# State planes kept on chip, a narrow class tile, and deeper buffers in the pass of scan and experts

**Profiler page.** The page is one execution under the profiler, slowest core; times in us unless marked ns, Lnnn a source line. Parts: engine busy times, 40 slices in busy tenths (PEclk is TensorE's granted clock), DMA queues, the critical chain, the costliest instruction groups (busy, mean ns, idle before and its releaser), DMA issues. The chain is left out here.

```text
span 2098.7 us, 36516 instructions
## 1 busy us (share of the span) xinstructions
PE 1885.3 (90%) x10746; PEld 1183.4 (56%) x10746; DVE 1490.7 (71%) x4148; ACT 940.6 (45%) x2120; POOL 982.0 (47%) x1658
## 2 busy tenths in 40 slices
PE   6997997999899999899997984888687899999997
PEld 5886773333788888577775331777564233333332
DVE  3334896777477776799995886566555988889881
ACT  1112664555122222444442443444342377777777
POOL 3554564555333333333332110576434766666662
PEclk9997999999899999999998996999898699999999
DMA  4331668875100000990002001367684044433420
GB/s 134 115 115 36 156 172 192 169 158 109 46 1 1 1 1 26 413 414 28 1 1 62 8 12 51 96 169 193 181 246 137 23 93 102 95 94 92 94 67 27
DMA packets 242419, 216.72 MB, mean 103 GB/s; under 512 B 117762, under 2 KB 216100, under 8 KB 242116
## 3 DMA queue, kind: packets, MB, share of 16 engines
q1 hardware_dynamic: 232596, 188.26, 33.2%
q0 software_dynamic: 9648, 26.36, 3.8%
HBM read 109.35 MB, written 104.82 MB: 102 GB/s over the span
## 5 line engine op out<-in xcount | busy, mean ns | idle before, releaser
L3035 DVE TENSOR_REDUCE attend_mx<-ps 128x1 f32<-128x512 f32 x512 | 320.2, 680 | 38.8 <-PE ps L2689 35.0
L2832 ACT ACTIVATE attend_w<-ps 128x512 f32<-128x512 f32 x512 | 280.2, 597 | 97.0 <-PE ps L2703 79.1
L2689 PE MATMUL ps<-keep_x,keep_o 96*128 96x512 bf16 x512 | 209.4, 414 | 7.7 <-DVE attend_mx L3035 6.0
L2703 PE MATMUL ps<-keep_o,keep_x 99*128 99x512 bf16 x512 | 191.6, 384 | 2.7 <-ACT attend_w L2832 2.7
L2689 PEld LDWEIGHTS ps<-keep_x,keep_o 96*128 96x128 bf16 x512 | 50.2, 99 | 193.7 <-DVE attend_mx L3035 145.4
L981 POOL TENSOR_TENSOR keep_early<-keep_early,first_causal 128x128 f32<-128x128 f32 x256 | 113.2, 458 | 86.7 <-ACT keep_early L949 85.7
L1003 DVE SCALAR_TENSOR_TENSOR keep_early<-ps,first_causal 128x512 f32<-128x512 f32 (+3 forms) x256 | 113.6, 484 | 48.1 <-PE ps L885 43.7
L949 ACT ACTIVATE keep_early<-ps 128x512 f32<-128x512 f32 (+3 forms) x256 | 98.6, 437 | 85.7 <-PE ps L885 85.5
L2721 PE MATMUL ps<-attend_w,keep_early 128*17 128x512 f32 x1024 | 135.5, 598 | 0.0
L1216 PE MATMUL ps<-mlp_zT,keep_early 128*128 128x128 f32 x1056 | 128.2, 280 | 8.0 <-ACT mlp_zT L1258 8.0
L1216 PEld LDWEIGHTS ps<-mlp_zT,keep_early 128*128 128x128 f32 x1056 | 121.9, 194 | 16.0 <-ACT mlp_zT L1258 16.0
(11 more groups left out here) (397 smaller groups left out, 4427.7 us busy)
## 6 DMA issues: line engine op xcount, KB each, us to landing
sorted<-keep_x SPq DMA_DIRECT2D x3, 14720.0 KB, 75.1
tok_xin<-in_xk SPq DMA_DIRECT2D x64, 256.0 KB, 2.6
qk_parts<-qkv_parts SPq DMA_DIRECT2D x33, 384.0 KB, 3.2
qk_parts<-moe_parts SPq DMA_DIRECT2D x33, 384.0 KB
keep_o<-qk_parts SPq DMA_DIRECT2D x16, 384.0 KB, 4.3
keep_x<-qk_parts SPq DMA_DIRECT2D x16, 384.0 KB, 5.6
moe_zs<-sorted SPq DMA_DIRECT2D x45, 128.0 KB, 2.9
sorted<-moe_zn POOLq DMA_DIRECT2D x42, 128.0 KB, 2.9
```

The costliest lines, as they stand in the source:

```text
L2689: nc.tensor.matmul(ps[:, MX + i % RING, :], qs[0:R, x.buf(0), h, t * P:(t + 1) * P], ks[0:R, x.buf(0), h, :], start=True, stop=True).then_ ...
L2703: nc.tensor.matmul(ps[:, SC + i % RING, :], ks[:, x.buf(2), HG * g + j, kt * P:(kt + 1) * P], qs[:, x.buf(2), HG * g + j, :], start=True, ...
L2832: nc.scalar.activation(w[:, j, kt % 2, :], ps[:, SC + (HG * k + j) % RING, :], ACT.Exp)\
L3035: nc.vector.tensor_reduce(mx[:, t, k:k + 1], ps[:, MX + (TB * k + t) % RING, :], AX, ALU.max)\
```

**Timings so far.**

| | before |
|---|---|
| time, median of 3 (lowest to highest) | 2097.51 us (2096.5 to 2102.67) |
| the profiled execution: time, span | 2100.46 us, 2098.7 us |
| mean granted TensorE clock | 0.946 |
| busy, share of the span: PE, VectorE, ScalarE, GpSimd | 90%, 71%, 45%, 47% |
| moved, mean rate | 216.72 MB, 103 GB/s |
| packets; of them under 512 B | 242,419; 117,762 |

**Computes.**

```python
h = tok(x)                                    # (8, 512, 256), then a class row ahead: (8, 513, 256)
h = h + first_attention(layernorm(h)); h = h + fp4_ffn(layernorm(h))
# state-space layer (_L1_attn_ref)
xz = x @ w_in.T + b_in; xc, z = split(xz); xc = silu(conv4(xc) + b_conv)
x_dbl = xc @ w_xproj.T; delta = softplus(xc @ w_dt.T + b_dt)
A = exp(-abs(x_dbl[..., :16]) * delta); Bx = x_dbl[..., 16:] * delta * xc[..., :16]
h_t = A_t * h_(t-1) + Bx_t                    # scan over 513 positions
out = pad(h) * z @ w_out.T                    # 16 states
# attention and experts (_L1_ffn_ref)
q, k, v = split(x @ W_qkv + b_qkv)            # 16 heads of 16
attn_out = softmax(q k.T / 4) v
top_g, top_i = top_k(softmax(x @ W_gate + b_gate), 2)
return attn_out + sum over the two of (x @ W_experts[e] + b_experts[e]) * gate
```

**Change tried.** The five planes are written from the state pass straight into the memory that the scan reads, each of its three products in its own transfer; only the first column still goes through device memory, in that pass. The wait for the planes' load goes, and an Exp is called at the head of ScalarE's stream. The class tile is projected to q and k for its eight rows alone, and neither split nor stored. `z` gets ten buffers in place of six, `parts` three in place of two, and the expert results use the ten `z` buffers. The last two tiles' stores are issued after the first six block loads. The loads of the third and fourth stack buffers move from among the block loads to the head of the attention pass.

```diff
...
                     def time(c):
-                        return io["ssm"][c].rearrange("(b n) t -> n b t", n=DS)[:, :, 0:1]
+                        return io["ssm"][c].rearrange("(b n) t -> n b t", n=DS)
...
-                rows = bass.ds(b * DS, DS)
+                rows = slice(b * DS, (b + 1) * DS)
                 sp.wait_ge(s_z16, n)
-                sp.dma_start(io["ssm"][Z_IN, rows, 1:SEQ], z16[:, :]).then_inc(s_oz, 16)
+                sp.dma_start(env.planes[rows, Z_IN, 1:SEQ], z16[:, :]).then_inc(s_oz, 16)
                 sp.wait_ge(s_xs, MI * n)
-                sp.dma_start(io["ssm"][X_IN, rows, 1:SEQ], xs[0:DS, 0, :]).then_inc(s_ox, 16)
+                sp.dma_start(env.planes[rows, X_IN, 1:SEQ], xs[0:DS, 0, :]).then_inc(s_ox, 16)
                 sp.wait_ge(s_prs, n)
-                sp.dma_start(io["ssm"][0:3, rows, 1:SEQ], pr[:, :]).then_inc(s_op, 16)
+                for c in range(3):
+                    sp.dma_start(env.planes[rows, c, 1:SEQ], pr[DS * c:DS * (c + 1), :]).then_inc(s_op, 16)
...
             sp.wait_ge(s_o0, 48)
-            batch(0)
-            with sp.Fori(1, B) as b:
+            sp.wait_ge(s_oz, 16)
+            sp.wait_ge(s_ox, 16)
+            sp.dma_start(env.planes[:, :, 0:1], io["ssm"].rearrange("c r t -> r c t"), allow_slow_non_contiguous=True).then_inc(s_o0, 16)
+            for b in range(B):
                 batch(b)
+            sp.wait_ge(s_o0, 64)
             sp.wait_ge(s_oz, 16 * (B + 1))
             sp.wait_ge(s_ox, 16 * (B + 1))
-            sp.wait_ge(s_op, 16 * B)
+            sp.wait_ge(s_op, 48 * B)
...
                 act.wait_ge(s_pr, n + 1)
-                past(act, s_op, 16 * (n - 1))
+                past(act, s_op, 48 * (n - 1))
                 nc.scalar.copy(pr[:, 0:w], ps[0:3 * DS, PR, 0:w]).then_inc(s_prs, 1)
...
     D_T, D_Y = (T_Z, GT), (7, CN)
-    NZ, NW, NY, NV = 6, 2, 10, 4
+    NZ, NW, NY, NV, NQ, NS = 10, 2, 10, 4, 3, 6
     LAST = 4
...
         ys = flat_o[:, 6 * S * 2:6 * S * 2 + SEQ]
-        x = flat_x[:, BLANK * D:BLANK * D + 5 * SEQ].rearrange("p (n t) -> p n t", n=5)
+        x = env.planes
         w_b = flat_x[:, 6 * S * 2:6 * S * 2 + B * D].rearrange("p (b d) -> p b d", b=B)
...
         rest = a.sb("rest", [P, 2, QK_W])
-        parts = a.sb("parts", [P, 2, 2, SLOTS, P], BF16)
+        parts = a.sb("parts", [P, NQ, 2, SLOTS, P], BF16)
         v = a.sb("v", [P, NV, NH, HD + 1])
...
         b_rep = a.sb("b_rep", [P, E, D])
-        zs_6 = a.sb("zs", [P, NZ, D])
-        zs = [zs_6[:, i, :] for i in range(NZ)] + [zT[:, i, :] for i in range(NY - NZ)]
-        y = [z[:, i, :] for i in range(NZ)] + [rest[:, i // 2, i % 2 * D:(i % 2 + 1) * D] for i in range(NY - NZ)]
+        zs_6 = a.sb("zs", [P, NS, D])
+        zs = [zs_6[:, i, :] for i in range(NS)] + [zT[:, i, :] for i in range(NY - NS)]
+        y = [z[:, i, :] for i in range(NY)]
         staged = zs_6.rearrange("p n d -> p (n d)")
...
         no = a.sb("no", [P, 1])
+        warm = a.sb("warm", [P, 1])
+        bias_4 = a.sb("bias_4", [P, 4])
...
-        s_out, s_vout, s_scat, s_zs, s_yout = (a.sems("out", 2), a.sems("vout", NV), a.sems("scat", NZ), a.sems("zin", NY),
+        s_out, s_vout, s_scat, s_zs, s_yout = (a.sems("out", NQ), a.sems("vout", NV), a.sems("scat", NZ), a.sems("zin", NY),
                                                a.sems("yout", NY))
...
         def _(sp):
-            sp.dma_start(x[:, :, :], io["ssm"].rearrange("c r t -> r c t")).then_inc(s_xin, 16)
             sp.dma_start(b_rep[:, :, :].rearrange("p e d -> p (e d)"),
...
                 .then_inc(s_in, 16)
-            for s, u, n in tiles():
+            def values_out(s):
                 sp.wait_ge(s_va, s + 1)
                 sp.dma_start(io["v_all"][s], v[:, s % NV, :, :].rearrange("p h d -> p (h d)")).then_inc(s_vout[s % NV], 16)
-                sp.wait_ge(s_p2, s + 1)
+
+            def parts_out(s):
+                u = (s - 1) % NQ
+                sp.wait_ge(s_p2, s)
                 sp.dma_start(io["qk_parts"][:, :, :, s, :].rearrange("m j p t -> p (m j) t"),
                              parts[:, u, :, :, :].rearrange("p m j t -> p (m j) t")).then_inc(s_out[u], 16)
+
+            values_out(0)
+            for s in range(1, NT - 2):
+                values_out(s)
+                parts_out(s)
                 if s == 12:
...
                     sp.wait_ge(s_ys, 2)
-                    for w in range(2):
-                        sp.wait_ge(s_out[w], 16 * 5)
+                    for w in range(NQ):
+                        sp.wait_ge(s_out[w], 16 * 2)
                     for w in range(NV):
-                        sp.wait_ge(s_vout[w], 16 * 3)
+                        sp.wait_ge(s_vout[w], 16 * 2)
                     env.heads.load_class(sp, io)
...
             for j in range(NSLOT):
+                if j == NS:
+                    for s in (NT - 2, NT - 1):
+                        values_out(s)
+                        parts_out(s)
+                    sp.wait_ge(s_qk, NT - 1)
+                    sp.wait_ge(s_v, NT)
                 row = sp.value_load(slot_row[0:1, j:j + 1], min_val=0, max_val=ROWS - P)
                 past(sp, s_dT, j - NY + 1)
-                if j == NZ:
-                    sp.wait_ge(s_qk, NT)
-                    sp.wait_ge(s_v, NT)
                 sp.dma_start(zs[j % NY], io["sorted"][bass.ds(row, P), :]).then_inc(s_zs[j % NY], 16)
-                if j == 12:
-                    sp.wait_ge(s_mm, NP)
-                if j >= 12 and j % 4 == 0 and j < 44:
-                    piece = (j - 12) // 4
-                    env.heads.load_piece(sp, io, 1, piece // 4, 2 + piece // 4, piece % 4)
...
+            def class_rows():
+
+                pe.wait_ge(s_zT, 1)
+                for m in range(4):
+                    for k in range(KD):
+                        last = nc.tensor.matmul(ps[:, QK[0], m * P:m * P + B], wqk[:, k, m * P:(m + 1) * P],
+                                                zT[:, 0, k * P:k * P + B], start=(k == 0), stop=(k == KD - 1))
+                last.then_inc(s_q0, 1)
+
             def project_qk(s):
-                if s == 0:
-                    pe.wait_ge(s_zT, 1)
-                past(pe, s_rest, s - 1)
+                past(pe, s_rest, s - 2)
+                if s == 2:
+                    pe.wait_ge(s_kq0, 1)
                 for m in range(4):
...
                 if i == 1:
+                    class_rows()
                     gate(0)
-                    project_qk(0)
                     project_v(0)
...
         def _(act):
-            act.wait_ge(s_xin, 16)
+            nc.scalar.activation(warm[:, :], env.eps[:, :], ACT.Exp)
             scan.wait(act)
...
             def first_part(s):
-                u = s % 2
-                act.wait_ge(s_qk, s + 1)
-                if s == 0:
-                    act.wait_ge(s_kq0, 1)
-                past(act, s_p2, s - 1)
-                past(act, s_out[u], 16 * (s // 2))
+                u = (s - 1) % NQ
+                act.wait_ge(s_qk, s)
+                past(act, s_out[u], 16 * ((s - 1) // NQ))
                 for n in range(4):
-                    last = nc.scalar.activation(part_at(u, 0, n), ps[:, QK[u], n * P:(n + 1) * P], ACT.Identity, bias=bias_of(n))
+                    last = nc.scalar.activation(part_at(u, 0, n), ps[:, QK[s % 2], n * P:(n + 1) * P], ACT.Identity, bias=bias_of(n))
                 last.then_inc(s_p0, 1)
...
             def third(s):
-                u = s % 2
-                pool.wait_ge(s_p1, s + 1)
-                nc.gpsimd.tensor_tensor(part_of(parts, u, 2), by_block(rest[:, u, :]), part_of(parts, u, 1), ALU.subtract)\
+                u = (s - 1) % NQ
+                pool.wait_ge(s_p1, s)
+                nc.gpsimd.tensor_tensor(part_of(parts, u, 2), by_block(rest[:, s % 2, :]), part_of(parts, u, 1), ALU.subtract)\
                     .then_inc(s_p2, 1)
...
                 nc.vector.tensor_copy(b_qk[:, n, :], bias_of(n).to_broadcast([P, P]))
+                nc.vector.tensor_copy(bias_4[:, n:n + 1], bias_of(n))
...
-            dve.wait_ge(s_xin, 16)
             ch.link(nc.vector.tensor_scalar(t[:, U, :], x[:, DT_IN, :], b_dt[:, :], None, ALU.add))
...
                 u = s % 2
-                dve.wait_ge(s_p0, s + 1)
-                past(dve, s_p2, s - 1)
+                dve.wait_ge(s_p0, s)
+                past(dve, s_p2, s - 2)
                 for n in range(4):
                     last = nc.vector.scalar_tensor_tensor(rest[:, u, n * P:(n + 1) * P], ps[:, QK[u], n * P:(n + 1) * P], bias_of(n),
-                                                          part_at(u, 0, n), ALU.add, ALU.subtract)
+                                                          part_at((s - 1) % NQ, 0, n), ALU.add, ALU.subtract)
                 last.then_inc(s_rest, 1)
...
-                dve.wait_ge(s_qk, 1)
-                for n in range(4):
```

(49 more changed lines are left out.)

**Outcome.** Faster: a run takes 1.7% less time than it did.

The changed kernel takes 2063.8 us (median of 4, 2061.66 to 2065.03) against 2097.74 us for the kernel before on the same chip: a ratio of 0.9833, 95% interval 0.9815 to 0.9851. The profiled execution has a span of 2061.9 us, 36.8 us less, and a mean granted clock of 0.947.

What follows compares the result with a forecast made beforehand. It took ScalarE's chain behind the planes' load, its buffer waits in the tiles, and TensorE's waits for block loads as bounds; 6 + 3 + 12 + 8 + 5 = 34 us off 2097.5 gave 2063 us, range 2044 to 2084.

Steps and rivals of the forecast that it cites:

- The scan: Head of the pass: with the planes already there ScalarE starts some 6 us earlier and VectorE's setup becomes the limit; 6 us.
- The class tile on eight rows: Start-up chain: the narrow tile takes 16 q and k matmuls, about 2 us, and the splitting out of it; 3 us.
- The tiles: Tiles: ten and three buffers take away most of ScalarE's 60 us of waits for stores and scatters; 12 us counted.
- the cap: Tiles: TensorE, GpSimd and the DMA engines limit the gain to at most 15%, some 24 us of 160.
- The first block: After the last tile: the block load, put ahead of two 384 KB stores, should land about 8 us earlier.
- The other waits for blocks: Blocks past the first: 9.8 us of waits, 5 counted back with the stack loads gone from that queue.
- The stack loads at the head of the attention: Attention's head: the moved 3.6 MB need some 18 us, are used some 100 us on, and should cost nothing.
- The strongest way to the other side: Tiles and attention: DMA engines set the pace, stack loads delay class rows and maxima; 2104 us; chance of slower 0.03.

**Why the time came out as predicted, and where its steps were wrong.**

The main cause of the gain is the third buffer for the split q and k. With two such buffers put back, and everything else changed, the kernel took 2086.01 us where the kernel before took 2100.47 us on that chip: 0.94% of the 1.67% that the change gives, or 19.7 us, is gone. In the trace the 31 tiles from the reading of tile 1's gate values to that of tile 32's take 152.5 us with two, 128.4 us with three and took 153.9 us before. The mechanism can be read off one cycle of the kernel before (ScalarE, GpSimd and the hardware queue, around 1405 us; start us, busy us):

```profile
1401.72 0.63 ACT L2198 ACTIVATE moe_parts<-ps,moe_bias_q 128x128 bf16<-128x128 f32 x2
...
1407.55 0.63 ACT L2198 ACTIVATE moe_parts<-ps,moe_bias_q 128x128 bf16<-128x128 f32 x2 [0.23 <-PE ps L2064]
...
1409.35 1.16 POOL L2251 TENSOR_TENSOR moe_parts<-moe_rest,moe_parts 128x512 bf16<-128x512 f32 x1
...
1410.54 0.37 SPq L1960 DMA_DIRECT2D qk_parts<-moe_parts  x1
...
1413.84 0.37 ACT L2198 ACTIVATE moe_parts<-ps,moe_bias_q 128x128 bf16<-128x128 f32 x1 [3.07 <-DMA qk_parts<-moe_parts]
```

A buffer is filled from 1401.72, gets its third part from 1409.35, is stored from 1410.54 and is taken again at 1413.84: 12.1 us, and with two of them no more than one tile in 6.1 us at that place. TensorE got through its own work for a tile in 3.4 us when nothing held it (at 1478 in the kernel before). A third buffer takes that bound away. The next one is GpSimd: with three buffers it waits for no other engine in the tiles and starts on a new pair of tiles every 8.8 us, 4.4 us a tile, where a pair took 10.4 us before and with two buffers put back. That this is what holds the tiles now is read from the trace and was not tested by a run.

The predicted 2063 us was met within 1 us, but not step by step; that the sum came out so close is luck:

- **The scan, 6 us expected: right.** VectorE goes from its setup straight into the scan, where it had idled 6.2 us before (1.5 for the load of the planes, 4.8 for ScalarE), and the scan ends 10.7 us after the pass's first instruction in place of 16.7.
- **The class tile on eight rows, 3 us expected: wrong, it cost 1.6 us.** The step counted 16 matmuls of about 2 us as saved. They are all still there, only narrower, and their price is the loading of weights. The weight loads (PEld) and the 16 matmuls with 128 columns (before) and with 8 (changed):

```profile
1313.12 3.53 PEld L2064 LDWEIGHTS ps<-moe_zT,keep_early 128*128 128x128 f32 x16
1313.18 3.76 PE L2064 MATMUL ps<-moe_zT,keep_early 128*128 128x128 f32 x16
```

```profile
1306.95 3.54 PEld L2074 LDWEIGHTS ps<-moe_zT,keep_early 128*128 128x128 f32 x16
1307.16 3.42 PE L2074 MATMUL ps<-moe_zT,keep_early 128*128 128x8 f32 x16
```

  Both loads take 3.5 us, and the matmuls 3.76 and 3.42 us. The page "TensorE: Matmul & The Clock Gate" of the Trainium skill, section "LDWEIGHTS (loading the stationary operand)", makes the load's time depend on the columns of the weights, not on their rows. This trace agrees as far as it goes: both loads have 128 columns and take the same time; no run here changes the columns of the weights. The clock did the rest, before and after (stretch, length, busy us of PE, PEld, DVE, ACT, POOL with instructions, clock, DMA share, GB/s):

```profile
1313.00:1317.00 4.00, 4.00 (x19) 4.00 (x20) 0.57 (x4) 0.58 (x2) 0.00 (x0) 0.50 0.00 0
1317.00:1319.70 2.70, 2.70 (x12) 2.18 (x12) 2.02 (x10) 1.14 (x4) 0.00 (x0) 0.68 0.01 3
1319.70:1325.00 5.30, 5.30 (x50) 5.28 (x48) 0.51 (x2) 1.52 (x4) 0.00 (x0) 1.00 0.10 29
```

```profile
1307.00:1311.00 4.00, 4.00 (x21) 4.00 (x19) 0.35 (x2) 0.93 (x3) 0.29 (x2) 0.50 0.00 0
1311.00:1315.30 4.30, 4.30 (x14) 3.41 (x14) 1.82 (x10) 0.00 (x0) 0.00 (x0) 0.50 0.12 36
1315.30:1321.30 6.00, 6.00 (x49) 5.97 (x48) 0.51 (x2) 2.04 (x7) 0.00 (x0) 0.88 0.00 0
```

  Before, TensorE worked from 1313 on with 128-column matmuls at 1.2 GHz and had 2.4 GHz at 1319.7. After, it worked through the narrow ones and what followed at 1.2 GHz until 1315.3 and had a mean of 0.88 from there. What that costs shows in a run with the same code here (the one with the stack loads put back among the blocks), in which the clock happened to rise sooner:

```profile
1311.50:1315.80 4.30, 4.30 (x19) 3.55 (x20) 1.28 (x7) 0.37 (x1) 0.00 (x0) 0.64 0.12 36
1315.80:1320.17 4.37, 4.37 (x40) 4.37 (x40) 0.42 (x1) 1.58 (x5) 0.00 (x0) 1.00 0.00 0
```

  There the stretch from the end of the scan to tile 1's gate values took 20.6 us, as before the change (20.5), where the changed kernel and the five other runs took 22.1 to 22.3. So the narrow tile gave nothing, and the later rise cost about 1.5 us. Why the rise mostly came later was not tested.
- **The tiles, 12 us expected: the mechanism was right, the size was 25.6 us.** The step that failed is the cap: it took DMA engines at 0.71 to 0.75 and GpSimd at 35.5 of 50 us for near their limits, and halved what the waits allowed. With the deeper buffers the DMA engines went to 0.97 at 247 GB/s, TensorE's clock stood at 1.00 in five of six stretches, and GpSimd, at 21.2 to 21.7 of 25 us and with nothing but its own gaps between, became the engine that the tiles follow. A cap by GpSimd was the right thought, but it has to be counted with those gaps: 8.8 us for a pair in place of 10.4 leaves 1.6 us for each of 15.5 pairs, some 25 us and not 12. The step also let the z and the part buffers share the gain. Put back alone, two part buffers cost the tiles 24.1 us and six z buffers 9.1 us, and both together 22.7 us: these waits run side by side, and the longer one counts.
- **The first block, 8 us expected: 7.0 us there, and little or nothing for the kernel.** The load did stand behind the last stores. But with the stores put ahead again the kernel's time was 0.9832 of that of the kernel before, against 0.9833, with intervals of 0.2% either way: the same stores among the blocks cost them 5.4 us.
- **The other waits for blocks, 5 us expected from moving the loads of the attention's third and fourth stack buffers: 1.2 us net.** The moved loads were priced well: with them back the 73 blocks (not 71, as the description says) take 4.5 us more to their last store. The stores of the last tiles, now among them, take the gain away again.
- **The stack loads at the head of the attention, no cost expected: right.** From its first maxima to the end the attention took 483.2 us before and 483.3 us after.
- **The strongest way to the other side**, DMA engines that set the pace of the tiles and a delayed attention, did not come about: the same traffic of the tiles ran at 247 GB/s, and the attention was not delayed.

So 6 + 3 + 12 + 8 + 5 = 34 stands against 6.1 − 1.6 + 25.6 + 7.0 + 1.2 = 38.3, less 0.7 us ahead of the pass, 0.7 us behind the blocks and 0.1 us in the attention, 36.8 us in the profile (33.9 in the medians). Tiles that gave 13.6 us more than expected covered the steps that gave less.

**What to carry to other kernels.**

A busy share under 0.75 says nothing of a limit while a buffer's cycle is longer than the tile: add up fill, split, issue and landing, divide by the number of buffers, and compare that with the work of the busiest engine for a tile, the gaps that it leaves between its own instructions counted in. Where two such waits run side by side, put each back alone, as they don't add up. And a transfer that is moved out of one wait should be followed to where it lands: here 7 us at the first block came back as 5 us in the blocks.

**What the runs showed of the hardware.**

Sixteen fp32 matmuls with 128x128 weights took 3.42 us with 8 moving columns and 3.76 us with 128, at 1.2 GHz, as the weight loads alone took 3.5 us in both. The end of the pass came with GpSimd's last store, not with TensorE's last product: with its stores following one another in 1.15 us at the least, GpSimd issued its last one 2.9 us after the last block product had begun (1563.9 to 1566.8), and the next pass's first maxima came 10.3 to 12.0 us after that store in all eight kernels, while they came 6.4 to 14.7 us after that product and 5.1 to 13.5 us after the hardware queue's last store. What GpSimd's rate of stores costs the blocks stays open. In the tiles GpSimd left 0.2 to 0.3 us ahead of each scatter, 57 gaps and 13.7 us in 120 us, so that it was full at a busy share of 0.85.
